# Routed attention in a two-layer adaLN kernel: rotary factors gathered with the tokens, softmax divided at its end, kept tokens added by matmuls

## The chip, the cores and the metric

The kernel runs on the 8 cores of one Trainium2 chip. Core 2b + h has batch b and returns half h of its 1024 tokens; the cores exchange nothing, and both cores of a batch do the whole first layer. The metric is the device time in microseconds (us) of the slowest core.

## The reference

The input is x, 4 x 1024 tokens of 128 features, and it passes two layers. Each layer adds an attention and a feed-forward part to x, both behind a layer norm that is shifted and scaled by the layer's condition, and both multiplied by a gate. The feed-forward part of the first layer is the one that the change is about. It routes: a weight for every token is computed, the 127 largest of 1024 are selected, and only these pass a small transformer block; the others are kept.

```python
x_sel = x[bidx, sel_idx]; pos_sel = position_ids[bidx, sel_idx]
hn = rmsnorm(x_sel, ln1)
q = rope(heads(hn @ wq), pos_sel); kk = rope(heads(hn @ wk), pos_sel)
v = heads(hn @ wv)
sc = jnp.einsum('bhqd,bhkd->bhqk', q, kk) / np.sqrt(hd) + m_sel[:, None]
a = jax.nn.softmax(sc, axis=-1)
o = jnp.einsum('bhqk,bhkd->bhqd', a, v).transpose(0, 2, 1, 3).reshape(b, kc, d) @ wo
x1 = x_sel + o
x2 = x1 + jax.nn.gelu(rmsnorm(x1, ln2) @ w1) @ w2
out = jnp.zeros_like(x).at[bidx, sel_idx].set(x2 * w_sel[..., None])
return out + x * (1.0 - sel_mask)[..., None]
```

There are 16 heads of 8 features, so rope turns each pair (f, f + 4) of a head by one of 4 angles of the token's position. The mask m_sel is a 127 x 127 selection out of a 512 x 512 array.

## The kernel before, in words

The kernel is written engine by engine: one block for each of SyncE (SP, all transfers), GpSimd (POOL), TensorE (PE), ScalarE (ACT) and VectorE (DVE). Each block is a queue that runs in the order in which it is written, and named semaphores make one engine wait for another. `link` makes an instruction wait for the one before it on the same engine. So the order of the work is written out by hand, and an instruction that waits holds all that stands behind it on its engine.

The first layer's attention runs in 8 pairs of heads (n) with 12 items each (m). Beside this loop other work is placed by `SIDE_AT` (L107): among it the gates (`mod0`, `mod1`), a rotated bias (`bias_rot`, at pair 1, item 9), and on GpSimd `prepare_weights` (L627), which makes rotated copies of wq and wk (`ffn_rot`, L632 and L633) and copies the rotary factors for every head (`trig_rep`, L643). GpSimd also adds up the exponentials of every item, and ScalarE's next exponentials wait for that.

Then comes the routed part, one chain of small steps for all 127 slots at once:

- VectorE ranks the tokens (L1640, L1644, L1732) and writes `pick`, a 0/1 matrix of 1024 tokens x 128 slots (L1737). TensorE gathers the selected tokens and their weights by 16 passes with `pick` into bank 4 (L968). While it waits, TensorE runs fillers (`stay_busy`, L705: bf16 matmuls of zeros with 512 columns, whose results nobody reads).
- VectorE multiplies by ln1 (L1742) and finds the reciprocal root r1 (L1744 to L1752). TensorE transposes the product (L981), ScalarE copies it (`hnT`, L1299). TensorE multiplies the repeated factors by `pick` (L984 to L987), then projects q, k and both of them with the rotated weights (L990), and v (L993). VectorE combines these to the turned q and k (L1759 to L1761), scales k by r1, which TensorE has laid along a row (L995), and spreads k to four heads (`k_diag`, L1765).
- TensorE selects the mask, first rows (L996 to L999), then, from ScalarE's copy, columns (L1011). Four score matmuls of four heads each follow (L1007).
- For each group of four heads VectorE adds the mask and finds the maximum (`masked`, L1769), ScalarE takes the exponentials with their sums (L1319), VectorE divides (`probabilities`, L1775), TensorE transposes (L1028), ScalarE copies, and TensorE multiplies by v (`values_mix`, L1017), in a layout that leaves heads at distances of 32 rows. This is copied by ScalarE and multiplied by wo, which is laid out in the same way (`wo_pad`, L500, L1034).
- VectorE adds the tokens (x1, L1793), finds the second reciprocal root and scales (hn, L1795). TensorE transposes and multiplies by w1 (L1044), ScalarE takes GELU straight from PSUM (L1336), TensorE multiplies by w2 (L1048), VectorE adds and scales by the gate and the token's weight (`proc`, L1798).
- TensorE scatters with the transposed `pick` (L1054). GpSimd has made x plus the kept tokens (L666 to L668) once `unpicked` (L1788) was there. VectorE adds the scattered rows to x (L1803) and takes the statistics of the next layer norm from x (L1805), half by half, then the scales (L1808). After the norm and its transposes the second layer's projections (L1063 and on) and rotary steps (L1822) follow.

`mm` is L697 and `transposes` is L701, so most of TensorE's rows have these lines; VectorE's products by `tt` have L1422, GpSimd's L591, and ScalarE's copies L1208.

## Time and profile before

| | us |
|---|---|
| median of 3 runs (lowest to highest) | 554.11 (552.67 to 555.57) |
| the profiled execution | 551.44 |
| span of its slowest core, core 6 | 549.7 |
| spans of the other cores | 525.1 to 547.0 |
| PE, DVE, ACT, POOL busy in core 6 | 481.5, 314.1, 233.1, 187.6 |

A row of the timeline gives start and duration in us, the engine, the line, the operation, what it writes and reads with the shapes of one instruction, and how many instructions were put together (x6); in brackets stands the time in which the engine sat idle before it, and what ended that. A float32 matmul is two passes and so two rows. TensorE is PE, and PEld are its weight loads. In the windows, PEclk is the granted clock as a share of 2.4 GHz, so that 0.50 is 1.2 GHz throughout. Lines are those of the kernel.

### The profile page before, as it was taken

What the parts mean: (1) busy time and instruction counts of PE and PEld (TensorE: products, weight loads), DVE (VectorE), ACT (ScalarE), POOL (GpSimd) and SP (SyncE); (2) the same over time, 40 slices, a digit from 0 to 9 for tenths busy, and PEclk for the clock granted to TensorE, in tenths of its full rate; (3) what the DMA queues carried; (4) which work ended last, traced back from release to release, by engine and by line L of the source; (5) the groups of instructions that cost most, each with busy time, mean ns of one, the idle gap of its engine ahead of it and who ended that gap; (6) DMA issues with size and microseconds to landing.
All of it is one profiled execution on the core that took longest, in us unless ns stands there. A gap on an engine that the chain in (4) does not pass through costs nothing.

```text
span 549.7 us, 9254 instructions; the slowest of 8 cores (525.1 to 549.7 us)
## 1 busy us (share of the span) xinstructions
PE 481.5 (88%) x3610; PEld 222.5 (40%) x3610; DVE 314.1 (57%) x647; ACT 233.1 (42%) x413; POOL 187.6 (34%) x198
## 2 busy tenths in 40 slices
PE   2899999999999999999999998887687788888874
PEld 1434434434434444444446675564431222222241
DVE  5553435643733635446263386655577989997056
ACT  2433243233333343433432221135331788888713
POOL 3033633853835729558292222105014000000002
PEclk9878888888888999999999996897985999999887
DMA  7666000100100001010010000000005300000000
GB/s 154 156 202 181 1 1 2 40 1 2 39 2 24 17 2 39 4 40 1 2 40 19 22 1 1 9 1 1 0 18 176 109 1 2 1 1 3 0 2 19
DMA packets 23923, 18.42 MB, mean 34 GB/s; under 512 B 11916, under 2 KB 20044, under 8 KB 23752
## 3 DMA queue, kind: packets, MB, share of 16 engines
q1 hardware_dynamic: 23880, 17.83, 12.1%
q8 instruction: 29, 0.48, 0.4%
q14 instruction: 14, 0.11, 0.1%
HBM read 14.89 MB, written 2.93 MB: 32 GB/s over the span
## 4 chain that ended last, share of the span: by engine, by line
PE 65%; DVE 19%; ACT 8%; issue 5%; POOL 2%; DMA 1%; SPq 0%; ACTq 0%; DVEq 0%; POOLq 0%
PE banks L697 64%; DVE pmax L1853 8%; ACT room L1208 2%; ACT room L1260 2%; ACT room L1391 2%; DVE room L1422 1%; DVE part_max L1529 1%; POOL room L591 1%; ACT room L1319 1%; DMA x<-in_x 1%; DVE room L1640 1%; PE banks L701 1%; DVE room L1931 1%; DVE stats L1454 1%; DVE h L1466 1%
## 5 line engine op out<-in xcount | busy, mean ns | idle before, releaser
L697 PE MATMUL banks<-room 50*128 50x256 bf16 (+14 forms) x1418 | 264.6, 456 | 19.6 <-ACT room L1391 4.4
L591 POOL TENSOR_TENSOR room<-room 128x512 f32<-128x512 f32 (+5 forms) x161 | 160.1, 997 | 320.2 <-PE banks L697 125.6
L1260 ACT ACTIVATE room<-banks 128x1024 f32<-128x1024 f32 (+1 forms) x96 | 77.8, 810 | 164.0 <-PE banks L697 156.6
L1529 DVE TENSOR_REDUCE part_max<-banks 128x2 f32<-128x1024 f32 (+2 forms) x96 | 91.7, 958 | 89.3 <-PE banks L697 88.8
L697 PEld LDWEIGHTS banks<-room 128*64 128x64 f32 (+4 forms) x1418 | 79.4, 137 | 154.7 <-issue 74.7
L1853 DVE TENSOR_REDUCE pmax<-banks 128x2 f32<-128x1024 f32 x64 | 75.6, 1220 | 10.8 <-PE banks L697 9.6
L1391 ACT ACTIVATE room<-banks 128x512 f32<-128x512 f32 x128 | 69.6, 598 | 7.4 <-PE banks L697 5.8
L1208 ACT ACTIVATE room<-banks 128x512 f32<-128x512 f32 (+3 forms) x80 | 45.8, 574 | 44.8 <-PE banks L697 39.4
L697 PE MATMUL banks<-room,v 128*9 128x256 f32 x512 | 41.6, 387 | 2.6 <-ACT room L1208 1.8
L697 PE MATMUL banks<-hT,w_qkv 128*128 128x512 f32 x64 | 35.7, 687 | 0.2 <-ACT hT L1211 0.2
L697 PEld LDWEIGHTS banks<-masks 64*128 64x128 bf16 x512 | 25.7, 100 | 21.0 <-issue 11.6
L697 PE MATMUL banks<-room,ones_bf 64*128 64x512 bf16 (+1 forms) x192 | 34.0, 346 | 0.0
L697 PE MATMUL banks<-masks 64*128 64x128 bf16 (+1 forms) x512 | 33.5, 211 | 0.0
L1520 DVE CAST room<-room 128x512 bf16<-128x512 f32 x16 | 6.8, 428 | 31.6 <-ACT room L1208 31.6
L697 PE MATMUL banks<-idle 128*128 128x512 bf16 x85 | 24.1, 434 | 0.0
L1514 DVE COPY room<-banks 128x512 f32<-128x512 f32 x16 | 11.0, 690 | 14.9 <-PE banks L697 14.9
L697 PEld LDWEIGHTS banks<-w_qkv,hT 128*128 128x128 f32 x128 | 16.6, 209 | 5.2 <-DVE room L1514 5.0
L697 PE MATMUL banks<-w_qkv,hT 128*128 128x128 f32 x128 | 18.4, 302 | 0.0
L697 PEld LDWEIGHTS banks<-hT,w_qkv 128*128 128x128 f32 x64 | 12.3, 212 | 14.2 <-issue 14.2
L697 PE MATMUL banks<-w_out,room 128*128 128x128 f32 x128 | 16.9, 290 | 0.5 <-DVE room L1422 0.5
L697 PEld LDWEIGHTS banks<-room,v 128*9 128x9 f32 x512 | 9.1, 88 | 19.6 <-ACT room L1391 15.4
L697 PEld LDWEIGHTS banks<-room,ones_bf 64*128 64x128 bf16 x192 | 10.4, 100 | 15.7 <-issue 14.0
(282 smaller groups left out, 389.0 us busy)
## 6 DMA issues: line engine op xcount, KB each, us to landing
room<-softmax_inverses SPq DMA_DIRECT2D x14, 256.0 KB, 3.8
room<-k_stack SPq DMA_DIRECT2D x3, 512.0 KB, 6.4
w_qkv<-in_L_attn_w_qkv SPq DMA_DIRECT2D x6, 224.0 KB, 4.9
k_stack<-room SPq DMA_DIRECT2D x6, 192.0 KB
mask_in<-in_attention_mask SPq DMA_DIRECT2D x1, 1024.0 KB
rope<-rope_constants SPq DMA_DIRECT2D x1, 1024.0 KB
room<-q_stack SPq DMA_DIRECT2D x3, 256.0 KB, 7.0
q_stack<-room SPq DMA_DIRECT2D x6, 96.0 KB
```

The costliest lines, as they stand in the source:

```text
L591: return pool.tensor_tensor(dst, a, b_, op)
L697: return pe.matmul(dst, lhsT, rhs, start=start, stop=stop)
L701: last = pe.transpose(dst[:, t * P:(t + 1) * P], src[:, t, :], eye)
L1208: return act.activation(dst, src, ACT.Copy)
L1260: act.activation(dst, banks[1][:, :, lo:HALF], ACT.Exp, scale=SCALE0).then_inc(sem("expd"), 1)
L1319: ins = act.activation(sc[:, hh, :], sc[:, hh, :], ACT.Exp, bias=sc_max[:, hh:hh + 1], accum_out=sc_sum[:, hh:hh + 1])
L1391: act.activation(ring1[n % RING1], bank[ST1_BANK[n % 3]], ACT.Exp, scale=SCALE).then_inc(sem("expd1"), 1)
L1422: return dve.tensor_tensor(dst, a, b_, op)
L1514: dve.tensor_copy(kT[n % 2][:, half_cols(c)], bank[projection_bank(n, 1, c)]).then_inc(sem("k_evac"), 1)
L1520: dve.tensor_copy(q_bf[:, half_cols(c)], qT[n % 2][:, half_cols(c)]).then_inc(sem("qb_cast"), 1)
L1529: dve.reduce_max(part_max[:, :, t, c], banks[max_pair(n, m)][:, :, 0:w], AX).then_inc(sem("row_max"), 1)
L1853: dve.reduce_max(pmax1[:, :, g, QT * (u % 4) + t, c], banks[(0, 3)[USE1["max", m] % 2]][:, :, :], AX).then_inc(sem("row_max1"), 1)
```

## The change

Seven things are done to the routed part; the second layer has no edit.

1. The rotary factors travel in the gather. The tokens' array gets 8 more columns, 4 cosines and 4 sines, filled once in `bias_rot` (for tokens from 512 on with the negated difference that the last slot needs); the gather has 145 columns instead of 129. The repeated factors, their matmuls and the rotated weights are gone.
2. q and k are projected with slots on the partitions (one matmul of 256 columns), turned there by VectorE with factors that already hold r1, and then transposed.
3. The mask rows are split: three quarters stand ahead of these transposes, one behind.
4. The softmax is divided at its end, after the values. Two of the four groups get their maximum subtracted by VectorE and one exponential for the whole group. The contexts come out with slots on the partitions, 8 columns a head, and `wo_pad` is gone.
5. The second root is applied behind w1: ScalarE copies, VectorE multiplies by the root along a row, ScalarE takes GELU.
6. The kept tokens are added to the scattered rows by matmuls with the identity into the same banks, ahead of the scatter; VectorE takes the statistics from PSUM, and ScalarE copies x out.
7. Fillers: 13 become 20 and 3 become 5 ahead of the gather; others are placed anew in the softmax.

```diff
 # GpSimd
-            pool.memset(wo_pad[:, :, :], 0.0).then_inc(sem("setup_pool"), 1)
...
-                pool.tensor_scalar(dst[:, :, 0:HD // 2], src[:, :, HD // 2:HD], -1.0, None, ALU.mult).then_inc(sem("rot_w"), 1)
-                pool.tensor_copy(dst[:, :, HD // 2:HD], src[:, :, 0:HD // 2]).then_inc(sem("rot_w"), 1)
...
-                for a in range(2):
-                    pool.tensor_copy(trig_rep[:, a, :, :].rearrange("p c (h f) -> p c h f", f=HD // 2),
...
             pool.wait_ge(sem("h_mod"), 2)
+            link(tt(kept[:, :, :], h[:, :, :], mod0[:, 3, :].unsqueeze(1).to_broadcast([P, T, D]), ALU.mult))
             pool.wait_ge(sem("unpicked"), 1)
-            link(tt(kept[:, :, :], h[:, :, :], unpicked[:, :].unsqueeze(2).to_broadcast([P, T, D]), ALU.mult))
-            link(tt(kept[:, :, :], kept[:, :, :], mod0[:, 3, :].unsqueeze(1).to_broadcast([P, T, D]), ALU.mult))
+            pool.wait_ge(sem("sc_exp"), NG)
+            link(tt(kept[:, :, :], kept[:, :, :], unpicked[:, :].unsqueeze(2).to_broadcast([P, T, D]), ALU.mult))
             tt(x[:, :, :], x[:, :, :], kept[:, :, :], ALU.add).then_inc(sem("x_kept"), 1)
 # TensorE
-                    last = mm(side[:, 0:2], const("rot1"), qk_bias[:, :])
+                    mm(side[:, 0:2], const("rot1"), qk_bias[:, :])
+                    pe.wait_ge(sem("last_trig"), 1)
+                    last = mm(side[:, HD:2 * HD], ones[:, :], last_trig[:, :, :].rearrange("p a f -> p (a f)"))
...
-            stay_busy(13, bank[3])
+            stay_busy(20, bank[3])
...
-            stay_busy(3, bank[3])
+            stay_busy(5, bank[3])
...
-                last = mm(bank[4][:, 0:D + 1], pick[:, t, :], h_room[:, t, :], start=t == 0, stop=t == T - 1)
+                last = mm(bank[4][:, 0:D + 1 + HD], pick[:, t, :], h_room[:, t, :], start=t == 0, stop=t == T - 1)
...
-            for n, w in enumerate((ffn_w[:, 0, :], ffn_w[:, 1, :], ffn_rot[:, 0, :], ffn_rot[:, 1, :])):
-                last = mm(bank[0][:, n * SLOTS:(n + 1) * SLOTS], w, hnT[:, :])
+            mm(bank[0][:, 0:2 * D], hnT[:, :], ffn_w[:, 0:2, :].rearrange("p n d -> p (n d)")).then_inc(sem("qkv_mm"), 1)
+            mm(bank[1][:, 0:D], hnT[:, :], ffn_w[:, 2, :]).then_inc(sem("qkv_mm"), 1)
+            masks_of(0)
+            masks_of(1)
+            masks_of(2)
+            pe.wait_ge(sem("rot_s"), 3)
+            pe.transpose(bank[6][:, 0:SLOTS], qk_s[:, 1, :], eye).then_inc(sem("qk_sT_mm"), 1)
+            pe.transpose(bank[7][:, 0:SLOTS], qk_s[:, 0, :], eye).then_inc(sem("qk_sT_mm"), 1)
+            masks_of(3).then_inc(sem("mask_mm"), 1)
...
+                for head in range(GH * n, GH * n + GH):
+                    last = mm(bank[0][:, head * HD:(head + 1) * HD], pT[:, head, :], v_s[:, head * HD:(head + 1) * HD])
...
+            transposes(bank[3], pick[:, 4:8, :]).then_inc(sem("pickT_mm"), 1)
+            pe.wait_ge(sem("sc_max"), 1)
+            transposes(bank[2], pick[:, 0:4, :]).then_inc(sem("pickT_mm"), 1)
...
+            for n, before in enumerate((4, 5, 2)):
+                stay_busy(before, bank[0])
+                probabilities_turned(n)
+            values_mix(0)
+            probabilities_turned(3)
+            for n, behind in ((1, 1), (2, 1), (3, 2)):
+                values_mix(n)
+                stay_busy(behind, bank[1])
+            pe.wait_ge(sem("row_dve"), ROW_DVE["contexts"])
+            pe.transpose(bank[7][:, 0:SLOTS], o_s[:, :], eye).then_inc(sem("row_pe"), 1)
...
+                    mm(bank[2 + t // 4][:, (t % 4) * P:(t % 4 + 1) * P], eye, x[:, t, :], start=t % 4 == 0, stop=False)
+            pe.wait_ge(sem("pickT"), C)
+            pe.wait_ge(sem("x_kept"), 1)
+            keep((0, 1))
             pe.wait_ge(sem("hn"), 2)
             pe.transpose(bank[7][:, 0:SLOTS], hn[:, :], eye).then_inc(sem("hnT_mm"), 1)
+            keep((2,))
...
+            pe.transpose(bank[6][:, 0:SLOTS], r2[:, :].to_broadcast([P, P]), eye).then_inc(sem("row_pe"), 1)
+            keep(range(3, T))
 # ScalarE
+            turned_pick(1)
             for n in range(NG):
                 act.wait_ge(sem("sc_max"), n + 1)
-                for hh in range(4 * n, 4 * n + 4):
-                    ins = act.activation(sc[:, hh, :], sc[:, hh, :], ACT.Exp, bias=sc_max[:, hh:hh + 1], accum_out=sc_sum[:, hh:hh + 1])
+                if n < SHIFTED_FROM:
+                    for hh in range(4 * n, 4 * n + 4):
+                        ins = act.activation(sc[:, hh, :], sc[:, hh, :], ACT.Exp, bias=sc_max[:, hh:hh + 1], accum_out=sc_sum[:, hh:hh + 1])
+                else:
+                    ins = act.activation(sc[:, 4 * n:4 * n + 4, :], sc[:, 4 * n:4 * n + 4, :], ACT.Exp)
...
-            act.activation(gelu[:, :, :], bank[0].rearrange("p (c s) -> p c s", c=FC), ACT.Gelu_apprx_tanh).then_inc(sem("gelu"), 1)
+            copy(gelu[:, :, :], bank[0].rearrange("p (c s) -> p c s", c=FC)).then_inc(sem("row_act"), 1)
+            act.wait_ge(sem("row_dve"), ROW_DVE["w1"])
+            act.activation(gelu[:, :, :], gelu[:, :, :], ACT.Gelu_apprx_tanh).then_inc(sem("row_act"), 1)
...
+                act.wait_ge(sem("x_read"), c + 1)
+                copy(x[:, 4 * c:4 * c + 4, :], bank[2 + c].rearrange("p (t d) -> p t d", t=4)).then_inc(sem("x_b"), 1)
 # VectorE
+            tt(across, projected_qk, turned_by[1], ALU.mult)
+            tt(straight, projected_qk, turned_by[0], ALU.mult).then_inc(sem("rot_s"), 1)
             dve.wait_ge(sem("rot_s"), 1)
+            tt(straight[:, :, 0, :], straight[:, :, 0, :], across[:, :, 1, :], ALU.subtract).then_inc(sem("rot_s"), 1)
+            tt(straight[:, :, 1, :], straight[:, :, 1, :], across[:, :, 0, :], ALU.add).then_inc(sem("rot_s"), 1)
...
-            mean_square(ntmp[:, 1:2], x1[:, :])
-            dve.scalar_tensor_tensor(hn[:, :], x1[:, :], ntmp[:, 1:2], ln_rows[:, 1, :], ALU.mult, ALU.mult).then_inc(sem("hn"), 1)
+            tt(hn[:, :], x1[:, :], ln_rows[:, 1, :], ALU.mult).then_inc(sem("hn"), 1)
+            mean_square(r2[:, :], x1[:, :], "row_dve")
...
-                tt(xv, xv, bank[2 + c].rearrange("p (t d) -> p t d", t=4), ALU.add).then_inc(sem("x_b"), 1)
...
+                    ins = dve.bn_stats(stats[:, t, :], x_now[:, t, :])
```

## Rows read from the trace of the kernel before

**Rows 1.** Spans and granted clock of the cores

```profile
core 6: 549.7 us, clock 0.896
```

**Rows 2.** Timeline of core 6, main loop around the prepared weights

```profile
109.75 1.16 POOL L643 COPY trig_rep<-trig 128x512 f32<-128x512 f32 x2
...
113.65 0.81 ACT L1260 ACTIVATE room<-banks 128x768 f32<-128x768 f32 x1 [2.36 <-POOL room L591]
...
114.51 0.82 PE L697 MATMUL banks<-room 64*128 64x256 f32 x4 [0.32 <-ACT room L1260]
```

**Rows 3.** Timeline of core 6, 345 to 355 us: modulation, ranks, fillers, gather

```profile
345.05 2.44 POOL L591 TENSOR_TENSOR h<-h,mod 128x512 f32<-128x512 f32 x2 [11.16 <-ACT h L1292]
...
349.39 0.85 PE L697 MATMUL banks<-ones_bf,room 128*128 128x1 bf16 x28 [1.95 <-DVE room L1640]
...
350.10 1.35 PE L697 MATMUL banks<-idle 128*128 128x512 bf16 x3
...
351.62 3.01 PE L697 MATMUL banks<-h,room 128*128 128x129 f32 x16 [0.16 <-DVE room L1422]
...
354.66 0.29 DVE L1422 TENSOR_TENSOR hn<-banks,ln_rows 128x128 f32<-128x128 f32 x1 [2.42 <-PE banks L697]
```

**Rows 4.** Timeline of core 6, 355 to 366 us: factors, projections, mask, scores

```profile
355.95 0.27 ACT L1208 ACTIVATE hnT<-banks 128x128 f32<-128x128 f32 x1
...
356.11 0.94 PE L697 MATMUL banks<-room,trig_rep 128*128 128x128 f32 x6 [0.26 <-ACT mask_pick L1208]
...
358.00 0.61 PE L697 MATMUL banks<-hnT,ffn_w 128*128 128x128 f32 x4
...
361.01 0.83 PE L697 MATMUL banks<-room,mask_in 128*128 128x128 f32 x6
...
365.03 1.13 PE L697 MATMUL banks<-room,qk_s 32*128 32x512 f32 x6
...
365.46 0.75 DVE L1772 SCALAR_TENSOR_TENSOR room<-banks,r_scaled,mask_sel 128x512 f32<-128x512 f32 x1
```

**Rows 5.** The chain of waits: start us, us, engine, tile, line, instructions

```profile
366.96 4.73 ACT room L1319 x24
```

**Rows 6.** Timeline of core 6, 366 to 381 us: softmax to x1, kept tokens

```profile
366.24 0.69 DVE L1773 TENSOR_REDUCE sc_max<-room 128x4 f32<-128x512 f32 x1
...
372.98 2.41 POOL L591 TENSOR_TENSOR room<-h,unpicked 128x1024 f32<-128x1024 f32 x1 [25.49 <-DVE unpicked L1788]
...
373.95 1.99 DVE L1422 TENSOR_TENSOR room<-room,sc_sum 128x512 f32<-128x512 f32 x1
...
378.23 2.35 POOL L591 TENSOR_TENSOR x<-x,room 128x1024 f32<-128x1024 f32 x1
...
380.50 0.29 DVE L1422 TENSOR_TENSOR x<-xs,banks 128x128 f32<-128x128 f32 x1 [4.56 <-PE banks L697]
```

**Rows 7.** Timeline of core 6, 382 to 402 us: hn to the second layer's rotary step

```profile
382.81 0.35 DVE L1795 SCALAR_TENSOR_TENSOR hn<-x,ntmp,ln_rows 128x128 f32<-128x128 f32 x1
...
385.11 0.60 ACT L1336 ACTIVATE room<-banks 128x512 f32<-128x512 f32 x1 [1.25 <-PE banks L697]
...
387.69 2.05 PE L697 MATMUL banks<-proc,room 128*128 128x128 f32 x16 [0.77 <-DVE proc L1798]
...
388.95 0.69 DVE L1422 TENSOR_TENSOR x<-x,banks 128x512 f32<-128x512 f32 x1 [1.32 <-PE banks L697]
...
393.04 0.17 DVE L1461 TENSOR_SCALAR nvar<-mv 128x8 f32<-128x8 f32 x1
...
397.62 1.72 PE L697 MATMUL banks<-hT,attn_w 128*128 128x512 f32 x2 [0.21 <-ACT hT L1211]
...
401.09 0.75 DVE L1822 SCALAR_TENSOR_TENSOR room<-banks,qk_bias,rope 128x512 f32<-128x512 f32 x1 [1.99 <-PE banks L697]
```

**Rows 8.** Windows: us, PE, PEld, DVE, ACT, POOL busy (x), PEclk, DMA share, GB/s

```profile
374.00:376.00 2.00, 1.43 (x13) 0.66 (x13) 1.94 (x1) 1.97 (x4) 1.92 (x2) 0.53 0.04 8
...
396.00:400.00 4.00, 3.69 (x12) 1.81 (x13) 1.28 (x3) 2.14 (x4) 0.00 (x0) 0.75 0.00 0
```

More of the change, by code:

```diff
@@ L160, in pair_uses1 @@
     return order
+SHIFTED_FROM = 2
+PT_ON_DVE = 1
+ROW_PE = {"contexts": 1, "contexts_T": 2, "wo": 3, "w1": 4, "r2_row": 5, "w2": 6}
+ROW_ACT = {"contexts_T": 1, "w1": 2, "gelu": 3}
+ROW_DVE = {"contexts": 1, "r2": 2, "w1": 3, "processed": 4}
 USES1 = pair_uses1()
@@ L496, in _ @@
                 load(attn_w[:, n, :], i[name])
-            sp.wait_ge(sem("setup_pool"), 3)
-            for a in range(GH):
-                load(wo_pad[32 * a:32 * a + HD, :, :], i["L0_ffn_wo"].rearrange("(g a d) n -> a d g n", a=GH, d=HD)[a])
             for n, name in enumerate(["L1_attn_bv", "L1_attn_bo"]):
@@ L1017, in values_mix @@
             def values_mix(n):
-                pe.wait_ge(sem("pT"), n + 1)
-                for a in range(GH):
-                    last = mm(bank[4 + n][32 * a:32 * a + 32, 0:SLOTS], v_pad[:, GH * n + a, :], pT[:, GH * n + a, :])
-                last.then_inc(sem("o_sT_mm"), 1)
-            stay_busy(11, bank[0])
-            for n in range(NG):
-                pe.wait_ge(sem("sc_norm"), n + 1)
-                if n == 1:
-                    pe.wait_ge(sem("unpicked"), 1)
-                transposes(bank[n], sc[:, 4 * n:4 * n + 4, :]).then_inc(sem("pT_mm"), 1)
-                if n:
-                    values_mix(n - 1)
@@ L1031, in _ @@
-            values_mix(NG - 1)
-            for g in range(NG):
-                pe.wait_ge(sem("o_sT"), g + 1)
-                last = mm(bank[0][:, 0:D], o_sT[:, g, :], wo_pad[:, g, :], start=g == 0, stop=g == NG - 1)
-            last.then_inc(sem("wo0_mm"), 1)
-            for c in range(C):
-                transposes(bank[2 + c], pick[:, 4 * c:4 * c + 4, :]).then_inc(sem("pickT_mm"), 1)
-            stay_busy(4, bank[7])
+                if n == PT_ON_DVE:
+                    pe.wait_ge(sem("pT_dve"), 1)
+                else:
+                    pe.wait_ge(sem("pT"), n if n > PT_ON_DVE else n + 1)
@@ new lines, in masked @@
+                most = dve.tensor_reduce(sc_max[:, heads], sc[:, heads, :], AX, ALU.max, negate=True)
+                if n < SHIFTED_FROM:
+                    most.then_inc(sem("sc_max"), 1)
+                else:
+                    link(most)
+                    tt(sc[:, heads, :], sc[:, heads, :], sc_max[:, heads].unsqueeze(2).to_broadcast(four), ALU.add).then_inc(sem("sc_max"), 1)
+            for n in range(NG):
+                masked(n)
+            dve.wait_ge(sem("thr_mm"), 1)
+            dve.tensor_scalar(unpicked[:, :], w_col[:, :], bank[1][:, 2 * P:2 * P + 1], None, ALU.is_le).then_inc(sem("unpicked"), 1)
@@ L1776, in probabilities @@
+            dve.wait_ge(sem("pT_mm"), PT_ON_DVE + 1)
+            dve.tensor_copy(pT[:, 4 * PT_ON_DVE:4 * PT_ON_DVE + 4, :], bank[4 + PT_ON_DVE].rearrange("p (a s) -> p a s", a=4)).then_inc(sem("pT_dve"), 1)
+            for n in range(SHIFTED_FROM, NG):
                 heads = slice(4 * n, 4 * n + 4)
                 dve.wait_ge(sem("sc_exp"), n + 1)
-                link(dve.reciprocal(sc_sum[:, heads], sc_sum[:, heads]))
-                tt(sc[:, heads, :], sc[:, heads, :], sc_sum[:, heads].unsqueeze(2).to_broadcast(four), ALU.mult).then_inc(sem("sc_norm"), 1)
@@ L1781, in _ @@
[L1781 to L1791 removed]
+                ins = dve.reduce_sum(sc_sum[:, heads], sc[:, heads, :], AX)
@@ L1802, in _ @@
                 dve.wait_ge(sem("sct_mm"), c + 1)
-                tt(xv, xv, bank[2 + c].rearrange("p (t d) -> p t d", t=4), ALU.add).then_inc(sem("x_b"), 1)
-                dve.wait_ge(sem("x_b"), c + 1)
-                statistics(x, range(4 * c, 4 * c + 4))
+                for t in range(4 * c, 4 * c + 4):
+                    ins = dve.bn_stats(stats[:, t, :], x_now[:, t, :])
+                ins.then_inc(sem("x_read"), 1)
+                dve.wait_ge(sem("x_read"), c + 1)
+                for t in range(4 * c, 4 * c + 4):
+                    ins = dve.bn_aggr(mv[:, t, :], stats[:, t, :])
```

197 lines of the change are left out of this document (99 added, 98 removed).

## The prediction, made before any run of the changed kernel

> **What bounds the kernel now.** I read the cores first: core 6 ends last, with a span of 549.7 us [rows 1]. That execution took 551.44 us, so 1.7 us lie around the span; the median of the three runs is 554.11 us, 0.5% above it. I make the sum against 551.44 us and move it by its difference onto the median.
>
> Then the timeline of core 6 around the changed stage, from the gather (351.62 us) to the first rotary step of the second layer (401.09 us) [rows 3, 7]: 49.5 us, 9% of the span. Nothing runs beside it that could set the end: each engine waits for the one before it, and no transfer lies on it. What shortens this line shortens the kernel. Three things are to be seen in it. Between the copy of hnT and the scores TensorE works without a break [rows 4], so passes taken from it count in full. In the softmax ScalarE is the slow one, 12 exponentials with their 12 accumulator reads in 4.73 us [rows 5]. And TensorE's clock falls to 1.2 GHz in two places, 374 to 376 us (granted 0.53) and in half of 396 to 400 us (0.75), each behind a stretch in which it mostly waited [rows 8]; the gather's 16 passes took 3.01 us, also behind a wait [rows 3].
>
> Last the main loop, for the weights that GpSimd prepares there: one exponential at 113.65 us waits for GpSimd, and TensorE loses 0.32 us by it [rows 2].
>
> **The change, part by part.** One pass of a float32 matmul of 128 columns costs 0.11 us at 2.4 GHz: four take 0.61 us and six 0.83 us [rows 4]; each matmul has two passes.
>
> *Main loop.* Gone from GpSimd's queue are the rotated weights and two copies of the factors (1.16 us for the two [rows 2]); new are two narrow TensorE passes (at most 0.2 us) and a wait in front of them for VectorE's last_trig, behind which the next pair's scores queue; VectorE has made it two steps earlier. VectorE's four new copies are under 32 columns and it has idle time there. Gain 0.3, cost 0.2: I take 0, bounds -0.3 and +0.4. The wo_pad fill and its four loads lie in the setup, on queues (GpSimd, SP) that nothing on the line waits for; 0. Without that cover the loads would cost their issue, a gain when removed.
>
> *Gather.* Seven more fillers close the 1.95 us in which TensorE waited before the rank matmuls [rows 3]. If that holds the clock, the gather's 16 passes of 145 columns cost 16 x 0.125 = 2.0 us and a tail instead of 3.01: gain 0.9. If it doesn't, five fillers at 0.45 us each (three took 1.35 [rows 3]) run from 350.10 to 352.35 us, past the 351.62 us at which the gather started: loss 0.8, and 0.1 for wider passes. Bounds -1.0 and +0.9; I take -0.9, since the filled stretch resembles those around it that kept their clock. GpSimd's first product for the kept tokens moves ahead, behind the modulation that ends at 347.49 us [rows 3]; at 2.4 us (a like product took 2.41 [rows 6]) it ends at 349.9, before the pick. 0.
>
> *Projection to scores.* From hnT (356.22 us) to the first masked score (365.46 us) are 9.24 us [rows 4]. Removed are the 16 passes that turned the factors: projections started at 358.00 us and can start at 356.25, -1.75. The rotated projections were four passes (-0.44), r1's transpose one (-0.11); two transposes come in (+0.22). The copy of the mask rows now falls beside the first score matmul: -0.25, an estimate. Sum -2.3. The rotation is VectorE's: two products of 256 and two of 128 elements, some 1.5 us behind r1, while TensorE has 24 mask passes (2.7 us); its cover is 0.5 us. If the operands in runs of four cost double, it is gone and 0.8 comes on the line. Bounds -2.5 and -1.5.
>
> *Scores to x1.* Today 365.46 to 380.50 us, 15.0 us [rows 4, 6]. New, from the first masked score: VectorE two groups of 0.75 + 0.69 [rows 4, 6] less overlap, 1.4 each, and two with a shift of 0.69 more, together 7.0. ScalarE first copies one half of the turned pick, which TensorE gives it only behind the scores (1.13 us [rows 4]), so it starts 0.5 us late, at 2.0; eight exponentials at 0.39 (3.15), one of 0.6 for a whole group, two copies of 0.6 [rows 5, 7] bring it to 6.9, the last group starts with VectorE's 7.0 and ends at 7.9. Then TensorE: transposes 0.45, three groups of eight passes 2.66, two fillers 0.44, tail 0.2: 11.65. Division 0.29, transpose 0.3, copy 0.27, output projection 0.4, handoffs 0.2: x1 at 13.1. Gain 1.9. VectorE's two sums and reciprocal end before the contexts: 0. Bounds -3.5 (no late start, narrow matmuls cheaper) and -0.5.
>
> *x1 to scatter.* The reciprocal root leaves the line: hn was 2.31 us behind x1 and 0.35 long [rows 6, 7], and is now a product at 0.3 to 0.65: -2.0. In return a copy (0.60) and a product (0.69) come between w1 and GELU, with handoffs +1.4 [rows 7]. Net -0.6. The root itself ends 2.6 us behind x1, its row at 2.9, w1's copy at 3.2: hidden by 0.3 us. A new gate stands here: hn's transpose queues behind two matmuls that wait for GpSimd's kept tokens, and ScalarE and VectorE wait for that transpose. GpSimd starts at the last exponential and takes 2.41 + 2.35 us [rows 6], to 12.8 in the count above; x1's product is ready at 13.4. Bounds -1.0 and 0.
>
> *Scatter to scales.* Two additions of 0.69 us and their links leave the 4.09 us between 388.95 and 393.04 [rows 7]: -1.4, as statistics read PSUM itself. The trace has VectorE at 0.69 us for 512 elements with an operand in PSUM [rows 7], the same as for the reduction from SBUF [rows 6], so I take the full gain. Another product with PSUM took 0.75 [rows 4]; 0.06 more for each of eight statistics would give back 0.5: bounds -1.5 and -0.9. The Trainium skill, VectorE: DVE Perf Modes, section on the TRN2 errata, speaks against the change here: it gives VectorE 120 cycles of fixed cost from PSUM and 58 from SBUF, an estimated 0.5 us for eight statistics, and a sum of -8.0 in place of -8.5. ScalarE's copies of x end 1.6 us before they are needed.
>
> *To the first rotary step.* TensorE's wait before the transposes shrinks by those 1.4 us. It ran at a granted 0.75 there, two passes in 1.72 us [rows 7, 8]; at 2.4 GHz those alone cost half. Bounds -2.1 and 0; I take -1.4.
>
> Sum: 0 - 0.9 - 2.3 - 1.9 - 0.6 - 1.4 - 1.4 = -8.5 us. That is 542.9 us for the profiled execution and 545.6 for the median; I say **545.5 us**.
>
> **The rivals.** *The clock still falls twice.* The context matmuls and the end of the stage run at 1.2 GHz as today [rows 8]: the 32 passes between exponential and x1 cost 3.6 us more, and the last 1.4 us don't come. 545.5 + 5.0 = 550.5 us. For it: TensorE still waits for each step. Against: the steps are closer and fillers stand between.
>
> *Kept tokens are the gate.* If the contexts come early or VectorE and GpSimd hold each other up, the kept tokens end last. VectorE's product at 373.95 us took 1.99 us for 0.69, beside a GpSimd product that began at 372.98 [rows 6]; one such hold is 1.3 us, and 0.45 us of matmuls follow it: 547.2 us. The Trainium skill, SBUF — State Buffer, section Who interferes with whom, has the later of the two block fully when VectorE has two SBUF inputs; the row agrees. By that rule hn's product, whose inputs both lie in SBUF, can't pass the kept tokens, so an early context gains nothing.
>
> *Slower: the whole stage at 1.2 GHz.* If the fillers fail from the gather on, every pass on the line doubles: gather 1.9, projections to scores 6.2, contexts 3.6, w1, w2 and keeping 2.4, scatter 0.9, end 1.4, in all 16.4 us at 0.11 us a pass (the gather's 0.9 not gained and 1.0 lost): 545.5 + 16.4 = 561.9 us. It decides once passes worth more than 8.5 of these 16.4 us run at the lower level. Against it: from 356 to 365 us TensorE has no waits now or later.
>
> *The removed work was hidden.* Then only the additions behind the scatter and the root go: 554.1 - 2.0 = 552.1 us, no change. Against it: the factor passes stand directly ahead of the projections, and the masked score waited for what follows them [rows 4].
>
> **How the numbers follow.** Forecast, 541 to 549: 0.70. Clock falls twice: 0.13. Kept tokens: 0.06, inside the forecast's range. Slower: 0.05. Hidden: 0.06. The range 540.5 to 550.5 takes the parts' best bounds together (-11.8, and 1.5 us for the spread of the runs) almost whole, and at its top the first rival. 0.5% of 554 us is 2.8, about what a measurement of this kernel can tell from no change: faster, under 551.3, holds the forecast, the gate and most of the first rival, 0.86; same 0.09; slower 0.05.
>
> **What would show it.** Right: projections directly behind hnT; first masked score 8.0 us behind hn's first product instead of 10.8; x1 13 us later; scales 2.7 us behind the first scatter half; granted clock near 1 in all of it. Wrong: TensorE waiting for rot_s or x_kept, statistics from PSUM longer than today's, a granted clock near 0.5 in the contexts, or a second layer longer than before.

## The result, and the profile after

The changed kernel takes 547.06 us (median of 4 runs, 546.14 to 547.74) where the kernel before takes 554.33 (4 runs, 552.67 to 555.57): a ratio of 0.986, 95% interval 0.981 to 0.990, 7.3 us less. The forecast was 8.5 us on the profiled execution, 545.5 us on the median.

In most executions of either kernel at least one pair of cores runs the main loop at a lower granted clock and reaches the gather some 22 us later, as cores 6 and 7 did before, so parts are compared core by core through the steps of the stage, and whole times only as medians. In a later session, cores that ended within 535 us had a median span of 528.2 us before (60 cores of 11 runs) and 518.8 us after (40 cores of 7 runs).

The profiled execution of the changed kernel took 546.14 us. From its cores view (span, granted clock), beside [rows 1]:

```profile
core 0: 519.2 us, clock 0.959
core 6: 544.4 us, clock 0.864
```

Windows of the changed kernel, cut at the steps of the stage: gather, hn's first product, first masked score, x1, scatter, scales, first rotary step. Columns: window and its length, TensorE busy, granted clock, DMA share, GB/s. Core 6 whole, then the window from masked score to x1 of cores 0 and 3:

```profile
core 6: us, PE busy (x), PEclk, DMA share, GB/s
351.99:354.18 2.19, 2.19 (x18) 1.00 0.18 55
354.18:363.06 8.88, 8.36 (x62) 1.00 0.00 0
363.06:376.80 13.74, 12.59 (x85) 0.92 0.01 2
376.80:383.46 6.66, 5.02 (x34) 0.92 0.00 0
383.46:387.18 3.72, 3.72 (x25) 1.00 0.00 0
387.18:393.80 6.62, 5.12 (x22) 1.00 0.00 0
...
340.54:353.70 13.16, 11.86 (x85) 1.00 0.01 2
...
339.25:354.66 15.41, 14.26 (x85) 0.81 0.01 2
```

The same steps for core 6 before, from [rows 3 to 7], and what each was to give:

```
step                       before   after   change   forecast   in cores at clock 1.00 after
gather to hn                 3.04    2.19    -0.85     -0.9       2.18 to 2.19 (all eight)
hn to first masked score    10.80    8.88    -1.92     -2.3       8.88 to 8.89 (all eight)
masked score to x1          15.04   13.74    -1.30     -1.9      13.16 to 13.17 (three)
x1 to scatter                7.19    6.66    -0.53     -0.6       6.52
scatter to scales            5.35    3.72    -1.63     -1.4       3.72 to 3.73 (all eight)
scales to first rope         8.05    6.62    -1.43     -1.4       6.61 to 6.62 (seven)
sum                         49.47   41.81    -7.66     -8.5      41.1
```

So the stage of core 6 gave 7.7 us of the 8.5, but its span only 5.3 (549.7 - 544.4). The rest went the other way: the gather starts at 351.99 us in place of 351.62 [rows 3], and from the first rotary step to the end it takes 150.6 us in place of 148.6 (span minus first rope, 549.7 - 401.09 and 544.4 - 393.80), in a second layer that the change leaves alone. Four of the six cores 0 to 5 of the changed kernel take 148.5 or 148.6 there, the other two of the six 146.7 and 147.0.

The timeline of core 6 after (start, length, engine, line, output and input, idle time before and its releaser):

```profile
113.18 0.81 ACT L1273 ACTIVATE room<-banks 128x768 f32<-128x768 f32 x1 [1.47 <-PE banks L686]
...
349.77 0.85 PE L686 MATMUL banks<-ones_bf,room 128*128 128x1 bf16 x28 [0.43 <-DVE room L1671]
350.48 1.24 PE L686 MATMUL banks<-idle 128*128 128x512 bf16 x5
351.99 2.15 PE L686 MATMUL banks<-h,room 128*128 128x137 f32 x16 [0.27 <-DVE room L1442]
355.88 0.89 PE L686 MATMUL banks<-ffn_w,hnT 128*128 128x256 f32 x4 [0.52 <-ACT hnT L1221]
360.49 1.12 PE L686 MATMUL banks<-room,q_sT 32*128 32x512 f32 x2
360.60 0.60 ACT L1221 ACTIVATE mask_rows<-banks 128x512 f32<-128x512 f32 x1 [0.62 <-PE banks L686]
361.54 0.94 PE L686 MATMUL banks<-room,mask_rows 128*128 128x128 f32 x6
...
369.69 0.96 PE L686 MATMUL banks<-room 128*128 128x8 f32 x8
370.38 0.62 ACT L1336 ACTIVATE room<-room 128x512 f32<-128x512 f32 x1
371.06 0.66 PE L690 MATMUL banks<-consts,room 128*128 128x128 f32 x4 [0.41 <-ACT room L1336]
373.15 2.34 POOL L592 TENSOR_TENSOR x<-x,room 128x1024 f32<-128x1024 f32 x1
374.66 0.29 DVE L1442 TENSOR_TENSOR o_s<-banks,sc_sum 128x128 f32<-128x128 f32 x1 [2.56 <-PE banks L686]
376.80 0.29 DVE L1442 TENSOR_TENSOR x<-xs,banks 128x128 f32<-128x128 f32 x1 [1.84 <-PE banks L686]
...
384.66 0.89 DVE L1843 BATCH_NORM_STATS2 stats<-banks 128x6 f32<-128x128 f32 x4 [1.25 <-PE banks L686]
385.88 0.86 DVE L1843 BATCH_NORM_STATS2 stats<-banks 128x6 f32<-128x128 f32 x4
```

To be seen: at 113.18 us the exponential that waited for GpSimd [rows 2] now waits for TensorE, 1.47 us in place of 2.36. The wait before the rank matmuls fell from 1.95 us [rows 3] to 0.43, and the gather, at full clock, from 3.01 to 2.15 us. The projections start with hnT (its copy ends at 355.73), in place of behind 16 other passes [rows 4]. The kept tokens are there at 375.49 us, before x1. The gather's passes have 137 columns (128 + 1 + 8), not the 145 that the list of changes and the forecast say; the slip hardly moved the sum, which priced the gather at 2.0 us and a tail.

### The profile page after: what moved, and what is told of

Its sections match the earlier page's. It is cut to its first block, busy times and chain, and to the rows that moved or that the text cites. A ratio compares the mean times of both kernels' runs of the same rounds, so it can differ in the third digit from the quotient of the medians.

```text
span 544.4 us, 9233 instructions; the slowest of 8 cores (516.8 to 544.4 us)
## 1 busy us (share of the span) xinstructions
PE 493.7 (91%) x3613; PEld 225.9 (42%) x3613; DVE 315.6 (58%) x648; ACT 231.9 (43%) x398; POOL 183.5 (34%) x192
## 3 DMA queue, kind: packets, MB, share of 16 engines
HBM read 14.82 MB, written 2.93 MB: 33 GB/s over the span
## 4 chain that ended last, share of the span: by engine, by line
PE 72%; DVE 13%; ACT 6%; issue 4%; POOL 3%; DMA 1%; SPq 0%; ACTq 0%; POOLq 0%; DVEq 0%
PE banks L686 70%; DVE pmax L1897 4%; POOL room L592 3%; ACT room L1221 2%; ACT room L1273 2%; DVE room L1442 1%; ACT room L1411 1%; DVE part_max L1553 1%; PE banks L690 1%; DMA x<-in_x 1%; DVE room L1671 1%; DVE room L1975 1%; PE banks L1175 1%; ACT room L1385 0%; ACT hT L1224 0%
## 5 line engine op out<-in xcount | busy, mean ns | idle before, releaser
L686 PE MATMUL banks<-room 50*128 50x256 bf16 (+14 forms) x1418 | 271.7, 462 | 16.4 <-ACT room L1273 3.9
L686 PEld LDWEIGHTS banks<-room 128*64 128x64 f32 (+4 forms) x1418 | 83.5, 140 | 155.9 <-issue 74.4
L686 PE MATMUL banks<-room,v 128*9 128x256 f32 x512 | 47.1, 434 | 1.0 <-ACT room L1221 0.4
L686 PE MATMUL banks<-idle 128*128 128x512 bf16 x95 | 30.0, 464 | 0.0
L1538 DVE COPY room<-banks 128x512 f32<-128x512 f32 x16 | 11.0, 691 | 14.6 <-PE banks L686 14.5
L686 PE MATMUL banks<-w_qkv,hT 128*128 128x128 f32 x128 | 18.5, 302 | 0.0
```

What stands on the lines that cost most here:

```text
L686: return pe.matmul(dst, lhsT, rhs, start=start, stop=stop)
L1538: dve.tensor_copy(kT[n % 2][:, half_cols(c)], bank[projection_bank(n, 1, c)]).then_inc(sem("k_evac"), 1)
```

## The experiments

Each is the changed kernel with one edit, unless said otherwise. Times in brackets after a step are those of the changed kernel. The windows shown are the step in question, in one core.

**The fillers ahead of the gather, as before the change.**

```diff
-            stay_busy(20, bank[3])
+            stay_busy(13, bank[3])
...
-            stay_busy(5, bank[3])
+            stay_busy(3, bank[3])
```

> The changed kernel with the two blocks of fillers ahead of the gather cut back to 13 and 3, as before the change. The gather's first pass to hn's first product takes 2.18 to 2.19 us in all eight cores of the changed kernel and took 2.85 to 3.73 us before. Theory (the longer fillers hold the clock through the gather): it goes back to 2.8 us or more in most cores, with a granted clock well under 1 in the window of the gather. Rival (the gather got faster for another reason, and the fillers are idle weight): it stays at 2.2 us in all cores. From hn's product on both expect the changed kernel's times.

Measured: 2.93 to 3.85 us in all eight cores (2.18), granted clock 0.56 to 0.73. The next step kept 8.88 to 9.04 us. The gather's gain is the fillers' alone. Core 2:

```profile
326.79:330.52 3.73, 3.73 (x18) 0.57 0.10 29
```

**The passes that turned the factors, put back as matmuls on a tile of ones.**

```diff
+            for a in range(2):
+                for c in range(MC):
+                    mm(bank[3][:, a * SLOTS:(a + 1) * SLOTS], ones[:, :], picked(c), start=c == 0, stop=c == MC - 1)
             pe.wait_ge(sem("hnT"), 1)
```

> The changed kernel with eight added matmuls (16 passes of 128 columns on a tile of ones, results unused) directly ahead of the projections, where the passes that turned the factors stood. The 16 passes can begin when the copy of the picks lands, about 0.2 us before hnT. Theory (these passes stood in full on the line): hn's product to the first masked score grows from 8.88 us by 16 x 0.11 - 0.2 = 1.55 us to 10.4 us. Rival (the removed passes were hidden behind VectorE's rotation, and the gain of the step came from the dropped projections and the r1 row): 8.9 to 9.2 us. Elsewhere the stage keeps its times.

Measured: 10.44 or 10.45 us in all eight cores (8.88), 1.56 us more against 1.55 expected. The passes stood on the line. They are worth 0.2 us less than their number times 0.11, because they had a start of that much on hnT. Core 2:

```profile
332.68:343.12 10.44, 10.18 (x78) 1.00 0.00 1
```

**Statistics from SBUF, the last part undone.** Its three calls of keep go (the first with its wait), as do ScalarE's copies of x, and VectorE gets its old loop:

```diff
-            keep((0, 1))
...
-                    ins = dve.bn_stats(stats[:, t, :], x_now[:, t, :])
...
+                tt(xv, xv, bank[2 + c].rearrange("p (t d) -> p t d", t=4), ALU.add).then_inc(sem("x_b"), 1)
+                dve.wait_ge(sem("x_b"), c + 1)
+                statistics(x, range(4 * c, 4 * c + 4))
```

> The changed kernel with its last part undone: no matmuls keep the tokens in PSUM, VectorE adds each scattered half to x and takes the statistics from x in SBUF, and ScalarE's two copies of x go. Theory (the two additions and their links lay in full on the line, and statistics cost the same from PSUM): the first scatter pass to the scales grows from 3.72 to about 5.3 us, and four statistics still take 0.86 to 0.89 us. Rival (VectorE pays about 60 cycles more for each instruction that reads PSUM, 0.25 us for four): four statistics take about 0.62 us and the step grows to 4.8 us only. A second rival (kept tokens as gate): if x1 to scatter gets shorter without the keeping matmuls, they were in the way; the theory expects the 6.7 us to stay within 0.3.

Measured: both times missed. Scatter to scales took 6.26 or 6.27 us in all eight cores (3.72), not 5.3 and not 4.8, and x1 to scatter 8.56 in seven of them (6.52 to 6.75). Four statistics from SBUF took 0.87 us, as the theory said and the rival (0.62) did not. Core 0, from masked score to scales, three windows, then a row of its timeline:

```profile
338.01:353.21 15.20, 14.02 (x83) 0.82 0.01 2
353.21:361.77 8.56, 4.82 (x18) 0.50 0.00 0
361.77:368.04 6.27, 6.26 (x30) 0.75 0.00 0
```

```profile
364.68 0.87 DVE L1471 BATCH_NORM_STATS2 stats<-x 128x6 f32<-128x128 f32 x4
```

Without the eight keeping matmuls TensorE stands at 1.2 GHz (0.50) from x1 to the scatter and into it, in seven cores of eight. So the run took away two things at once: VectorE's additions came back, and the matmuls in the waits for w1, r2 and GELU went. The next run parts them.

**The same, with the keeping matmuls back as dummies.** The kernel of the run before, with keep called where the change calls it, into a bank that nobody reads:

```diff
-                    mm(bank[2 + t // 4][:, (t % 4) * P:(t % 4 + 1) * P], eye, x[:, t, :], start=t % 4 == 0, stop=False)
+                    mm(bank[4][:, (t % 4) * P:(t % 4 + 1) * P], eye, x[:, t, :])
```

> The kernel of the run with statistics from SBUF, with the eight keeping matmuls back in their places on TensorE, their results unused, so that only VectorE's two additions stand against the changed kernel. Theory (in that run two things were lost: the additions cost 1.6 us behind the scatter, and the missing matmuls let the clock fall, which cost the other 0.9 us there and 2 us between x1 and the scatter): first scatter pass to scales 5.35 us and x1 to scatter 6.5 to 6.8 us in most cores, with a granted clock of 1.00 in the scatter. Rival (the additions themselves cost 2.5 us, the clock is a bystander): 6.27 us again.

Measured: scatter to scales 5.35 or 5.36 us in all eight cores, at clock 1.00, as before the change [rows 7]; x1 to scatter 6.51 to 6.90. The additions cost 1.63 us, the missing matmuls the other 0.9 and the 1.9 before it. Core 7, both steps:

```profile
354.46:361.12 6.66, 5.13 (x34) 0.89 0.00 0
361.12:366.48 5.36, 5.36 (x32) 1.00 0.00 0
```

The last step tells a third thing: scales to the first rotary step took 7.66 to 8.87 us in all eight cores, at 0.63 to 0.79. Without the additions, in the other runs here and the first profile, that step fell to the lower clock in 17 of 88 cores; with them, in this run, the one before and the kernel before the change, in 17 of 24.

**The root back on the line.**

```diff
-            tt(hn[:, :], x1[:, :], ln_rows[:, 1, :], ALU.mult).then_inc(sem("hn"), 1)
-            mean_square(r2[:, :], x1[:, :], "row_dve")
...
+            mean_square(r2[:, :], x1[:, :])
+            dve.scalar_tensor_tensor(hn[:, :], x1[:, :], r2[:, :], ln_rows[:, 1, :], ALU.mult, ALU.mult).then_inc(sem("hn"), 1)
...
-            act.activation(gelu[:, :, :], gelu[:, :, :], ACT.Gelu_apprx_tanh).then_inc(sem("row_act"), 1)
+            act.activation(gelu[:, :, :], bank[0].rearrange("p (c s) -> p c s", c=FC), ACT.Gelu_apprx_tanh).then_inc(sem("row_act"), 1)
```

> The changed kernel with one part undone: r2 is found before hn's second product, which it scales, and GELU reads w1's product straight from PSUM; the row of r2, the copy and VectorE's product between w1 and GELU go. Theory (the root left the line and a copy and a product came in for it): x1 to scatter grows from 6.66 us in the slowest core by 0.5 to 0.7 us, to 7.2 or 7.3, close to the 7.19 us of the kernel before. Rival (the root is late, r2's row gates the product, so the part brings nothing): 6.5 to 6.8 us. Rival (the idle TensorE ahead of w1 lets the clock fall, and the part is worth more than the sum says): w1's eight passes at twice their time and 7.6 us or more.

Measured: 8.73 to 9.88 us (6.5 to 6.75), more than the theory's 7.3: the third case, though not quite as told, for in core 0 it was w2's eight passes (1.67 us for 1.16) and the keeping ones ahead of them that slowed, not w1's. Core 0:

```profile
355.06:364.03 8.97, 6.17 (x33) 0.75 0.00 0
```

**The same, with eight fillers in the wait for the scaled hn.**

```diff
             keep((0, 1))
+            stay_busy(8, bank[1])
```

> The kernel of the run with the root back on the line, with eight fillers in the 1.9 us in which TensorE waited there for the scaled hn. Theory (of the 2.4 us which that run lost between x1 and the scatter, 0.6 is the root's own and the rest is TensorE at 1.2 GHz behind the long wait): x1 to scatter 7.1 to 7.3 us in most cores at a granted clock near 1, as the kernel before had it. Rival (the chain itself is 2.4 us longer): 8.7 to 9.0 us whatever the clock.

Measured: 7.35 to 7.64 us; 7.35 in the two cores that held 1.00. So the part alone is worth 7.35 - 6.52 = 0.83 us, and the other 1.4 us or more of the run before were the clock behind a 1.9 us wait. Core 0:

```profile
353.24:360.59 7.35, 5.86 (x42) 1.00 0.00 0
```

**No shift on VectorE: ScalarE makes all 16 exponentials head by head.**

```diff
-SHIFTED_FROM = 2
+SHIFTED_FROM = 4
```

> The changed kernel with all 16 exponentials made one head at a time by ScalarE with its accumulator, as before the change; VectorE neither shifts nor sums the last two groups. Theory (moving half of the exponents' shift to VectorE relieves ScalarE, the slow engine of the softmax): ScalarE needs 16 x 0.385 = 6.2 us in place of 3.1 + 1.2, VectorE's masked scores end 1.4 us earlier, and x1 comes 0.7 to 1.3 us later: masked score to x1 13.9 to 14.5 us in cores at a granted clock of 1.00 (13.17 in the changed kernel). Rival (VectorE's seven us from the first masked score set this stage, so relieving VectorE pays as much as it costs): 13.0 to 13.4 us.

Measured: 16.8 to 18.5 us (13.16 to 15.41), all cores below full clock, so that the step itself can't be read against 13.17. What can is the last group's transposes, which nothing at the lower clock precedes: 372.30 - 362.63 = 9.67 us behind the first masked score in core 7, where the changed kernel has 371.06 - 363.06 = 8.00. The shift brings 1.67 us, more than the 0.7 to 1.3 expected: that sum counted the exponentials alone, but ScalarE's two copies of turned probabilities, 0.6 us each, stand between them, and it waits 0.27 us for the second. The rival falls. The other 2 us or more by which the step is longer came behind these transposes, with the clock at 0.50 (from 374.3 us in core 7).

```profile
372.30 0.66 PE L690 MATMUL banks<-consts,room 128*128 128x128 f32 x4 [1.33 <-ACT room L1334]
```

**No fillers in the softmax.** All three calls of stay_busy (two stand in loops, 16 fillers in all) between the scores and the output projection go.

> The changed kernel without the 16 fillers between the scores and the output projection. Theory (the clock decides between 13.2 and 15.4 us from the first masked score to x1, and the fillers only half hold it): the clock falls in all eight cores, earlier than in the changed kernel; masked score to x1 14.5 us or more in every core, and x1 to scatter 6.7 us or more. Rival (fillers on the path cost 0.44 us and hold nothing): 12.7 us in the cores that had 13.2, and the same spread over the cores as before.

Measured: clock 0.63 to 0.86 in all eight cores; 16.14 to 16.74 us in six and 13.71 and 13.89 in two; x1 to scatter 7.24 to 7.58. The fillers hold the clock, if not always; two cores came in under the expected 14.5 us. Core 3:

```profile
338.84:355.25 16.41, 13.10 (x69) 0.67 0.00 0
```

**More fillers in the softmax.**

```diff
-            for n, before in enumerate((4, 5, 2)):
+            for n, before in enumerate((7, 6, 3)):
...
             values_mix(0)
+            stay_busy(2, bank[4])
```

> The changed kernel with seven more fillers in the three waits for the exponentials (7, 6 and 3 in place of 4, 5 and 2) and in the wait for the last one (2, where there was none). The changed kernel has a granted clock of 1.00 from the masked score to x1 in three cores of eight (13.2 us) and 0.81 to 0.92 in five (13.7 to 15.4 us). Theory (the clock falls behind these waits, and the forecast's 13.1 us is what the chain takes at 2.4 GHz): 13.2 to 13.4 us in all eight, and x1 to scatter 6.5 us in all. Rival (the clock falls for the narrow context matmuls, not for the waits): the same spread as in the changed kernel.

Measured: 13.57 or 13.58 us at 1.00 in six cores, 13.67 and 13.88 in two (0.99, 0.96), whose clock was down in the next step (7.39 and 7.58 us). The clock does what the theory says in most cores, yet the step is 0.4 us longer than 13.17: the added fillers delay the third group's transposes, and its copy on ScalarE stands ahead of the last exponential. Gather to first rope: 41.5 us in six cores, 42.5 and 42.9 in two; in the changed kernel 41.1 in three and 41.8 to 44.7 in five. Core 0:

```profile
341.19:354.76 13.57, 13.19 (x90) 1.00 0.01 2
```

**A reordered kernel.** The mask rows are copied in two parts, the pick's copy moves, the third group's contexts go ahead of the last group's transposes, and fillers stand in the waits for GELU and for the processed tokens (2 and 3):

```diff
+            copy(mask_rows[:, 0:3, :], side[:, 0:3 * P].rearrange("p (c s) -> p c s", c=3)).then_inc(sem("mask_rows"), 1)
...
-            turned_pick(1)
             for n in range(NG):
...
             turned_probs(3)
+            turned_pick(1)
...
             values_mix(0)
+            values_mix(2)
             probabilities_turned(3)
-            for n, behind in ((1, 1), (2, 1), (3, 2)):
+            for n, behind in ((1, 1), (3, 2)):
```

> The changed kernel with four edits: three quarters of the mask rows are copied before the last quarter is made (which goes to a bank of its own); ScalarE copies both halves of the turned pick behind the last probabilities, so that its exponentials start when the first maxima are there; the third group's context matmuls go ahead of the last group's transposes, into the wait for the last exponential; and five fillers stand in the waits for GELU and for the processed tokens. Theory (the 0.25 us that the mask rows were to give did not come because their copy still ends last there; the late start of ScalarE and the last group set x1): hn's product to masked score 8.88 to 8.55 us; masked score to x1 12.2 to 12.7 us in cores at full clock; x1 to scatter 6.5 us; gather to rope 39.8 to 40.4 us in most cores against 41.1 to 44.7. Rival (the mask rows' copy is hidden by the wait for k_diag, and VectorE alone sets the softmax): 8.9 us and 13.2 us. The clock may still fall in some cores, which gives 0.5 to 2 us more there.

Measured: half the theory and half the rival. hn to masked score stayed at 8.88 or 8.89 us. Masked score to x1 is 12.30 us in the one core at full clock, and 12.60 to 13.71 in seven at 0.82 to 0.93. Core 7 shows why the mask rows gave nothing; core 4 where the clock falls:

```profile
360.24 1.12 PE L686 MATMUL banks<-room,q_sT 32*128 32x512 f32 x2
360.35 0.28 ACT L1224 ACTIVATE mask_rows<-banks 128x128 f32<-128x128 f32 x1 [0.45 <-PE banks L686]
361.29 0.94 PE L686 MATMUL banks<-room,mask_rows 128*128 128x128 f32 x6
...
345.88 0.96 PE L686 MATMUL banks<-room 128*128 128x8 f32 x8
346.90 1.69 PE L686 MATMUL banks<-room 128*128 128x8 f32 x8
```

The copy ends at 360.63 us, and the matmuls that want it start at 361.29 as they would have: they queue on TensorE behind the first group's two score passes, which take the time up to there. And in core 4 the context matmuls go from 0.96 to 1.69 us for eight, the one block right behind the other but for a filler, with hardly a wait since the first exponential. The clock falls in that way among the contexts of six cores; in core 6 only behind them. Its median time was 547.56 us against 552.26 for the kernel before, and 543.37 for the changed kernel beside it: no gain.

**The same order with fillers between the contexts.** The split of the mask rows is left out; (4, 4, 2) fillers ahead of the transposes, one behind the first context group, two behind the third and the second each, three behind the last, and one more ahead of the output projection. That is seven fillers more than in the reordered kernel (20 for 13), not the eight that the expectation counts.

> The reordered kernel with the split of the mask rows left out (it moved nothing) and eight more fillers, five of them between and behind the context matmuls. In the reordered kernel TensorE hardly waited from the first exponential to the contexts, and yet the granted clock fell in the middle of the context matmuls in six cores of eight; with more fillers in the changed kernel's own order it fell in two. Theory (what ends the full clock is the run of narrow context matmuls with few fillers between, and the chain with these fillers takes 12.3 + 0.4 to 0.8 us): masked score to x1 12.7 to 13.1 us at a granted clock of 1.00 in six or more cores, gather to rope 40.6 to 41.1 us in those. Rival (the waits between x1 and the scatter, or the neighbours of the core, end it): the clock falls in as many cores as without the fillers, 13 to 14.5 us there.

Measured: 12.81 or 12.82 us at 1.00 in six cores, 14.93 at 0.82 in two; gather to first rope 40.7 us in five. The two cores of the lower clock keep the cause from being settled altogether. Its median is 542.57 us (8 runs; before, beside it, 551.17). Cores that ended within 535 us had a median of 518.0 us (44 cores), where the changed kernel had 518.8. So the order with its fillers is worth 0.35 us a core at full clock (13.17 - 12.82), and no more than that can be claimed. Core 4:

```profile
339.87:352.68 12.81, 12.41 (x87) 1.00 0.01 2
```

**The changed kernel again, unedited.**

> The changed kernel itself, unedited, beside the reordered one on the same chip. The theory expects the times of its first profile: 2.18, 8.88, 13.2 to 15.4, 6.5 to 6.8, 3.72 and 6.6 to 8.2 us for the steps from the gather to the first rotary step, with the clock falling in another set of cores, and 0.985 to 0.99 of the kernel before.

Measured: 543.37 us (7 runs) against 552.26, a ratio of the medians of 0.984. 2.18, 8.88 and 3.72 us in all eight cores; masked score to x1 13.16 in two, 15.09 to 15.60 in six; x1 to scatter 6.52 to 6.71. The clock falls in six cores in place of five, and not in the same ones: core 0 had held it in the first profile, core 4 had not.

## Why the forecast came out as it did

**Gather: right.** -0.85 for -0.9, and by the fillers, as the run with the old numbers shows.

**Projection to scores: right in kind, 0.4 us too much.** Two terms were mis-sized. The 16 factor passes were put at 1.75 us; put back they cost 1.56. And the 0.25 us for the mask rows' copy beside the first score pass was no gain: the copy lay there before the change too, ahead of the row at 365.03 us [rows 4], so that nothing was left to hide. In core 6 before:

```profile
362.89 1.12 PE L697 MATMUL banks<-room,qk_s 32*128 32x512 f32 x2
363.00 0.60 ACT L1208 ACTIVATE mask_rows<-banks 128x512 f32<-128x512 f32 x1 [3.31 <-PE banks L697]
```

The reordered kernel shows that it gates nothing. VectorE's rotation stayed covered. (The sign "8.0 us behind hn's first product" doesn't follow from the forecast's own term, 10.8 - 2.3 = 8.5, and was missed at 8.88; the best bounds add up to -11.9, not -11.8, which moves nothing.)

**Scores to x1: the length of the chain right, one link of it and the clock not.** The forecast's 13.1 us is what the chain takes where the clock holds, 13.16 to 13.17. It held in three cores of eight in the first profile and in two in the second. In core 6 it fell right behind the last contexts (0.74 from 374 to 375 us, then 0.50), and gave back 0.6 us; in core 3 it fell among them (0.50 from 349 us), the most of all, 2.2. This is the first rival, at a part of its price: it named the contexts, but also the end of the stage, which kept its clock in seven cores of eight. It should have had more than 0.13.

The link is the last exponential. The forecast has it start with VectorE's last shift and end at 7.9 us; it ended at 7.94 (371.00 - 363.06), but VectorE was done at 6.82. What held it, in core 6, is ScalarE's copy of the third group's turned probabilities, which stands ahead of it and waited 0.61 us for TensorE, where two fillers stood ahead of that group's transposes (from 368.82 us):

```profile
369.19 0.69 DVE L1442 TENSOR_TENSOR room<-room,sc_max 128x512 f32<-128x512 f32 x1
369.25 0.60 PE L690 MATMUL banks<-consts,room 128*128 128x128 f32 x4
369.89 0.60 ACT L1221 ACTIVATE room<-banks 128x512 f32<-128x512 f32 x1 [0.61 <-PE banks L690]
```

That the time came out all the same is in part luck. The last group's transposes also tell where the gain lies. They start 10.54 us behind the first masked score before (376.00 - 365.46), 9.67 without the shift and 8.00 after. Before, they waited for VectorE's division of 1.99 us beside GpSimd [rows 6]. From there to x1 the new chain is the longer one: 5.16 us at full clock (core 0, 348.54 to 353.70), where the old one took 4.50 at a granted clock of 0.50. The 0.9 us between 10.54 and 9.67 fit the division that left, but no run undid the division alone, and the two kernels differ in more than that. Core 6 before:

```profile
373.54 0.43 PE L697 MATMUL banks<-room 128*32 128x128 f32 x8
376.00 1.12 PE L701 MATMUL banks<-consts,room 128*128 128x128 f32 x4 [0.57 <-DVE room L1422]
```

**x1 to scatter: right in sum, short of one thing.** -0.53, and -0.67 (7.19 to 6.52) where the clock held; the part alone 0.83. That the keeping matmuls hold the clock there was not in the forecast, which priced them at nothing: without them the step takes 8.56 us in seven cores.

**Scatter to scales: right, a little more.** -1.63 for -1.4, all VectorE's additions. What the Trainium skill says in VectorE: DVE Perf Modes, section on the TRN2 errata (120 cycles from PSUM, 58 from SBUF) isn't seen here for the statistics: four took 0.89 and 0.86 us from PSUM, and 0.87 from SBUF in the run that went back to it. The sum of -8.0 that the forecast worked out from it would have been further off, by its 0.5 us, in this step.

**Scales to first rope: right for core 6, by the clock, and with luck.** In the four cores that had full clock there before, the step took 6.6 us before and after, so the term is none for them. With the additions the fall is more frequent, in 17 of 24 cores against 17 of 88; that the longer wait is what does it was not tried by itself. For each core it stays a matter of chance, and the forecast's -1.4 came true because the slowest core had lost its clock there before and kept it after.

**Kept tokens: not the gate.** They end at 375.49 us, 1.3 us before x1, and in core 0, whose clock held, 0.7 us before it (352.97 and 353.70). VectorE's product of 1.99 us [rows 6] is gone with the order; its division at 374.66 us, beside GpSimd's sum, took 0.29, as such products take without one. That agrees with the Trainium skill, SBUF — State Buffer, section Who interferes with whom, by which an instruction with one SBUF input isn't held.

**The other two rivals fall.** The removed work was not hidden: 16 passes put back cost 1.56 us. And the stage did not run at 1.2 GHz as a whole: from the gather to the first masked score, and from the scatter to the scales, the granted clock was 1.00 in all eight cores.

**Outside the stage: 0 was right as far as can be seen, but for the second layer.** GpSimd no longer gates the exponential at 113 us, but no earlier start of the gather is shown: the medians of cores that ran the main loop at full clock are 328.26 us in six before and 327.65 in four after, with a spread of some 3 us, and in the later runs with the same code up to there they lie between 327.0 and 328.9. The second layer of core 6 is 2 us longer (150.6 for 148.6), one of the prediction's own signs of being wrong, as is the clock of 0.50 among core 3's contexts. No edit explains it, and its size is within what differs anyway: over the cores that stretch takes 147.2 to 154.8 us before, and 145.1 to 153.5 in the two profiles of the changed kernel. What sets it was not tried.

## What to carry to other kernels

On a line of small dependent steps, count what each pass taken away does for TensorE's clock, not only its time: the same edit was worth 0.8 or 2.4 us, and 1.6 or 2.5, by whether some matmul stood in the wait next to it. A part that keeps TensorE busy for a purpose (here tokens added up by an identity) pays twice. And before a wait is put down to the copy that its row names, see when that copy ended; what stood between may be the engine's own queue.

## What the runs showed of the hardware

An 8-column float32 pass took 0.12 us (0.95 or 0.96 us for eight), as much as a pass of 128 columns (0.11): narrowing the context matmuls saved no time. The kernel before was even quicker there: its eight passes of 128 columns with 32-column weights, four heads side by side, took 0.43 us at full clock (core 6, 373.54 us). A division at the end with the contexts in that old layout was not run. And the granted clock fell in the middle of a run of 8-column passes that followed each other almost without a wait (0.96, then 1.69 us for eight), in six cores of eight; with fillers between them, it fell in two. Which of the two it was, their width or the waits before, isn't settled. The clock's fall is not even the same on all cores of one execution, though they run the same instructions: 13.16 and 15.41 us for the same step, side by side.
